# Fifteen expert tiles per layer: eleven of 256 rows and four of 128, or eight of 256 and seven of 128

**Profile.** One profiled execution on the slowest core, in us unless ns is written; L12 is line 12 of the kernel. 1 busy time (PEld: TensorE's weight loads), 2 busy tenths in 40 slices (PEclk: granted clock), 3 DMA queues, 4 the chain that ended last, 5 costly groups with the idle time before them and its releaser, 6 DMA issues.

```text
span 3988.5 us, 109528 instructions
## 1 busy us (share of the span) xinstructions
PE 3867.1 (97%) x42801; PEld 2437.4 (61%) x42801; DVE 2956.2 (74%) x3827; ACT 2767.8 (69%) x5702; POOL 1061.5 (27%) x1794
## 2 busy tenths in 40 slices
PE   7999999999999999999999999999999999999988
PEld 5555556655665656557865565566556665558845
DVE  7888888888888888883058888888888888772065
ACT  2777777777777777774257777777777777663255
POOL 4121112211222235441044333333434331120021
PEclk9999999999999999999999999999999999989999
DMA  5333323333332344336644334333334333236522
GB/s 172 69 80 85 73 72 89 89 72 94 81 83 78 95 106 115 99 97 200 215 103 113 86 91 105 91 98 97 97 95 109 95 80 80 65 92 202 194 60 86
DMA packets 277172, 409.02 MB, mean 103 GB/s; under 512 B 65066, under 2 KB 191474, under 8 KB 263794
## 3 DMA queue, kind: packets, MB, share of 16 engines
q1 hardware_dynamic: 273582, 393.62, 36.9%
q0 software_dynamic: 3072, 8.39, 0.7%
HBM read 265.87 MB, written 123.31 MB: 98 GB/s over the span
## 4 chain that ended last, share of the span: by engine, by line
PE 51%; ACT 2%; DVE 2%; issue 1%; POOL 1%; DMA 0%; another core or an unknown queue 0%; ACTq 0%; DVEq 0%; SPq 0%; POOLq 0%
PE ps_acc L1260 14%; PE ps_r L1197 10%; PE ps_p L1229 9%; PE ps_p L1385 5%; PE ps_r L1397 5%; PE ps_r L1321 2%; ACT probs L1078 2%; PE ps_r L1202 1%; DVE part_max L1591 1%; PE ps_r L1306 1%; PE ps_p L1223 1%; PE ps_r L1316 1%; PE ps_r L1307 1%; PE ps_r L1308 1%; PE ps_p L1236 1%
## 5 line engine op out<-in xcount | busy, mean ns | idle before, releaser
L1591 DVE TENSOR_REDUCE part_max<-ps_p 128x2 f32<-128x1024 f32 (+3 forms) x2560 | 2624.0, 1060 | 609.7 <-PE ps_p L1229 402.0
L1078 ACT ACTIVATE probs<-ps_r 128x512 f32<-128x512 f32 (+1 forms) x4608 | 2335.4, 575 | 712.6 <-PE ps_r L1197 440.3
L1197 PE MATMUL ps_r<-q_stack,k_stack 54*128 54x512 f32 (+3 forms) x5120 | 1386.1, 394 | 49.3 <-ACT probs L1078 36.2
L1229 PE MATMUL ps_p<-k_stack,q_stack 52*128 52x512 f32 (+3 forms) x5120 | 1253.3, 429 | 26.0 <-DVE part_max L1591 22.4
L1260 PE MATMUL ps_acc<-probs,v_head 128*17 128x256 f32 x19456 | 1154.1, 363 | 5.7 <-ACT probs L1078 4.4
L1197 PEld LDWEIGHTS ps_r<-q_stack,k_stack 54*128 54x128 f32 x5120 | 737.0, 188 | 283.3 <-ACT probs L1078 228.0
L1260 PEld LDWEIGHTS ps_acc<-probs,v_head 128*17 128x17 f32 x19456 | 491.9, 97 | 477.0 <-issue 228.1
L1229 PEld LDWEIGHTS ps_p<-k_stack,q_stack 52*128 52x128 f32 x5120 | 560.6, 186 | 296.3 <-DVE part_max L1591 152.2
L1202 PE MATMUL ps_r<-id,mk 64*128 64x64 bf16 x3598 | 285.3, 195 | 0.0
L1700 DVE COPY xf<-ps_r 128x256 f32<-128x256 f32 x52 | 22.1, 425 | 349.1 <-PE ps_r L1397 349.1
L1029 POOL TENSOR_TENSOR bk<-bk,y_sb 128x256 f32<-128x256 f32 x104 | 76.4, 734 | 697.8 <-ACT y_sb L1129 697.7
(11 more groups left out here) (191 smaller groups left out, 3179.2 us busy)
## 6 DMA issues: line engine op xcount, KB each, us to landing
q_stack<-parts SPq DMA_DIRECT2D x378, 128.0 KB
k_stack<-parts SPq DMA_DIRECT2D x378, 128.0 KB
parts<-pa SPq DMA_DIRECT2D x128, 256.0 KB
parts<-pb SPq DMA_DIRECT2D x128, 256.0 KB
probs<-w_dram SPq DMA_DIRECT2D x30, 1024.0 KB, 5.8
o_sums<-acc_sb SPq DMA_DIRECT2D x1008, 17.0 KB
swp<-tmp SPq DMA_DIRECT2D x128, 128.0 KB, 2.9
bk<-recips SPq DMA_DIRECT2D x58, 256.0 KB
```

Of the source, the lines that this page charges most:

```text
L1078: act.activation(probs[:, at % PBUF, u, 0:w], block_bank(g, n, u)[:, 0:w], ACT.Exp)\
L1197: mm = pe.matmul(bank[:, col:col + QW - q0], ks[s][r, kb * P:(kb + 1) * P], qs[s][r, qt * QW + q0:(qt + 1) * QW], start=fresh, stop=True, ...
L1229: mm[u] = pe.matmul(banks[:, u, col:col + w], qs[s][r, qb * P:(qb + 1) * P], ks[s][r, kc * QW:kc * QW + w], start=fresh, stop=True, skip_g ...
L1591: mm = dve.tensor_reduce(part_max[:, :, qb, kc], ps_p[:, p1_banks(g, n), col:col + w], AX_X, ALU.max)
```

**Starting point.**

| | before |
|---|---|
| time, median of 3 runs | 3949.17 us (3946.05 to 3955.8) |
| profiled execution, its own time | 3990.67 us |
| its span in the profile | 3988.5 us |
| TensorE matmul busy | 3867.1 us (97%) |
| VectorE busy | 2956.2 us (74%) |
| ScalarE busy | 2767.8 us (69%) |
| GpSimd busy | 1061.5 us (27%) |
| expert stages on TensorE | 1833.55 to 2019.12 us and 3609.86 to 3795.43 us |

**Reference program.**

```python
SL, BS, HS, FF, E, TOPK = (512, 2, 256, 1024, 8, 2)
xf = x.reshape(-1, hs)
flat_idx = expert_indices.reshape(-1)
order = jnp.argsort(flat_idx)
tok = order // top_k
tokens_per_expert = jnp.bincount(flat_idx, length=n_exp).astype(jnp.int32)
xs = xf[tok]
h = jax.nn.gelu(jax.lax.ragged_dot(xs, w1, tokens_per_expert), approximate=False)
ys = jax.lax.ragged_dot(h, w2, tokens_per_expert)
ys = ys * flat_w[order][:, None]
out = jnp.zeros_like(xf).at[tok].add(ys)
...
x = x + _L0_attn_a_ref(_layernorm(x, axis=-1), ...)
x = x + _L0_ffn_ref(_layernorm(x, axis=-1), ...)
x = x + _L0_attn_b_ref(_layernorm(x, axis=-1), L0_attn_b_W_KQV, L0_attn_b_W_O)
x = x + _L0_ffn_ref(_layernorm(x, axis=-1), ...)
```

**Modification.** Eight tiles have 256 rows and seven have 128, in turn (a wide one first); there are still 15. The slots for rows fall from 11 x 256 + 4 x 128 = 3328 to 8 x 256 + 7 x 128 = 2944. When the wide tiles run out, two narrow tiles that are free, taken from the end, hold what a wide one would have held, so the routing table has more operations. The sorted rows are zeroed in 23 pieces of 128 rows in place of 13 of 256.

```diff
-WIDE, NARROW = 11, 4
+WIDE, NARROW = 8, 7
...
-ZERO_PIECES = ROW_SLOTS // ET
+ZERO_PIECES = ROW_SLOTS // P
...
     for i in range(ETILES):
-        found.append(next(narrow) if i % 3 == 0 and 0 < i <= 3 * NARROW else next(wide))
+        found.append(next(narrow) if i % 2 else next(wide))
...
-                    to = xs[i * ET:(i + 1) * ET, :].rearrange("(a b) d -> a (b d)", b=L // D)
+                    to = xs[i * P:(i + 1) * P, :].rearrange("(a b) d -> a (b d)", b=L // D)
...
-                    sp.dma_start(to, zero.broadcast_to([ET * D // L, L])).then_inc(xs_zeroed, 16)
+                    sp.dma_start(to, zero.broadcast_to([P * D // L, L])).then_inc(xs_zeroed, 16)
...
-                yield from done(dve.tensor_tensor(rest_of, rest_of, narrow_of, ALU.mult))
...
-                yield from done(dve.tensor_tensor(before, before, over_tiles(rest_of), ALU.mult))
-                yield from done(dve.tensor_tensor(rank, rank, before, ALU.add))
+                yield from done(dve.tensor_tensor(before, before, over_tiles(narrow_of), ALU.mult))
                 yield from done(dve.tensor_tensor(rank, rank, over_tiles(base_of), ALU.add))
+                yield from done(dve.tensor_scalar(ranks, rank, float(WIDE * ET), float((NARROW - 2) * P), ALU.is_ge, ALU.mult))
+                for i in range(1, NARROW // 2):
+                    yield from done(dve.tensor_scalar(totals, rank, float((WIDE + i) * ET), float(-2 * ET), ALU.is_ge, ALU.mult))
+                    yield from done(dve.tensor_tensor(ranks, ranks, totals, ALU.add))
+                yield from done(dve.tensor_tensor(totals, over_tiles(rest_of), ranks, ALU.subtract))
+                yield from done(dve.tensor_tensor(totals, totals, before, ALU.mult))
+                yield from done(dve.tensor_tensor(rank, rank, ranks, ALU.add))
+                yield from done(dve.tensor_tensor(rank, rank, totals, ALU.add))
...
                 for e in range(E):
-                    for cols, to in ((slice(0, WIDE), tiles_to), (slice(WIDE, ETILES), narrow_to)):
+                    for cols, to in ((slice(0, WIDE), tiles_to), (slice(WIDE, ETILES), narrow_to),
+                                     (slice(ETILES, ETILES + NARROW), tiles_to)):
...
+                odd, paired = expert_f[:, WIDE:ETILES], expert_f[:, ETILES:ETILES + NARROW]
+                yield from done(dve.tensor_scalar(paired, paired, float(-E), 1.0, ALU.add, ALU.mult))
+                yield from done(dve.scalar_tensor_tensor(out=paired, in0=odd, scalar=float(E), in1=paired,
+                                              op0=ALU.is_ge, op1=ALU.mult))
+                yield from done(dve.tensor_tensor(odd, odd, paired, ALU.add))
```

More of the change, by code:

```diff
@@ L28 @@
 ET = 2 * P
-WIDE, NARROW = 11, 4
+WIDE, NARROW = 8, 7
 ETILES = WIDE + NARROW
 ROW_SLOTS = WIDE * ET + NARROW * P
-ZERO_PIECES = ROW_SLOTS // ET
-assert ROW_SLOTS % ET == 0
+ZERO_PIECES = ROW_SLOTS // P
 def rows_needed():
@@ L43, in rows_needed @@
         small = sum(1 for r in rests if 0 < r <= P)
-        worst = max(worst, whole + sum(1 for r in rests if r > P) + max(0, small - NARROW))
+        pairs = max(0, NARROW - small) // 2
+        worst = max(worst, whole + sum(1 for r in rests if r > P) + max(0, small - NARROW) - pairs)
     return worst
@@ L442, in build @@
             (table_scratch(5 * E * J + i * E, E) for i in range(9))
-        choice, slot_f, expert_f, ramp = (table_scratch(6 * E * J + i * J, n) for i, n in enumerate((J, J, ETILES, ETILES)))
+        choice, slot_f, expert_f, ramp = (table_scratch(6 * E * J + 2 * i * J, n)
+                                          for i, n in enumerate((J, J, ETILES + NARROW, ETILES + NARROW)))
         bv_cols, bo_bc = scratch(8, KD * P).rearrange("p (k n) -> p k n", k=KD), scratch(9, D)
@@ L1672, in routing_table @@
                     yield from done(mm)
+                odd, paired = expert_f[:, WIDE:ETILES], expert_f[:, ETILES:ETILES + NARROW]
[3 more added lines that the diff above has]
+                yield from done(dve.tensor_tensor(odd, odd, paired, ALU.add))
                 yield from done(dve.tensor_scalar(expert_f, expert_f, float(E - 1), 1.0, ALU.min, ALU.mult))
-                dve.tensor_copy(expert_of[:, :], expert_f).then_inc(table_ready, 1)
+                dve.tensor_copy(expert_of[:, :], expert_f[:, 0:ETILES]).then_inc(table_ready, 1)
             for j in AHEAD + NEXT_ROWS:
@@ L1773 @@
         "ramp_in": np.ascontiguousarray(np.broadcast_to(
-            np.concatenate([np.arange(WIDE), np.arange(NARROW)]).astype(np.float32), (P, ETILES))),
+            np.concatenate([np.arange(WIDE), np.arange(NARROW), WIDE + (NARROW - 1 - np.arange(NARROW)) // 2])
+            .astype(np.float32), (P, ETILES + NARROW))),
         "e_w": g["L0_ffn_expert_weights"], "e_idx": g["L0_ffn_expert_indices"],
```

**After the run.** Run time went down by 0.83%.

| | before | with the change |
|---|---|---|
| time, median | 3952.49 us (4 runs, 3946.05 to 3965.81) | 3924.51 us (4 runs, 3914.19 to 3928.22) |
| ratio, 95% interval | | 0.9917 (0.9899 to 0.9934) |
| profiled execution: own time, span | 3990.67, 3988.5 us | 3924.12, 3922.3 us |
| TensorE matmul busy | 3867.1 us | 3808.2 us |
| first expert stage | 185.57 us | 167.66 us |

The ratio is worth 33 us (26 to 40) of the 3952 us; the medians lie 28 us apart. It is a gain, but smaller than forecast. The span of the first profile of before was a poor measure of it: that execution took 40 us more than the timed ones. The lengths of the stages, from the first w1 multiplication to the end of the last w2 multiplication in the chain of waits, aren't touched by that.

The account below looks back on a forecast made before the run. The prediction took TensorE to bound the expert stages, with all tiles computed whatever the routing. Its sum was 3949.2 - 42.2 (three halves fewer per stage) + 1 (zeroing and vector operations) = 3908 us, between 3900 and 3919.

Parts of the forecast that it names:

- The price of a half: Expert stages: each half costs about 7.04 us on TensorE; 26 halves become 23, saving 21.1 us per stage, 42.2 us overall.
- The turning: Expert stages, TensorE turning the next tile's rows: some 0.13 us per half, on top of 6.91 us.
- a small price of its own: Narrow tiles in the expert stages: claimed to cost half a wide one, with no fixed cost per tile to see.
- the start of the stage: Tile 2's weights queue behind a 1 MB load, wanted 7 us sooner; a wait up to 3 us per layer possible.
- The 1 us for the longer table and the ten more zeroing transfers: Attention loop: ten added zeroing transfers and about a dozen small vector operations, taken as 1 us.
- The starting point: Time of the kernel before, taken as 3949.2 us, from which the forecast gain was subtracted.
- The way to the other side: Loads lag narrow tiles; TensorE waits about 3.3 us before 14 later tiles, ending near 3960 us; no separate chance given.

**Why the prediction was wrong.**

The forecast was 3908 us, 41 us under before, between 3900 and 3919; measured were 3924.5 us and 33 us (26 to 40). The direction and the mechanism were right, the size was too large.

**The price of a half was right.** The prediction took 7.04 us per half of 128 rows and three halves fewer per stage, 21.1 us. With a wide tile in second place and nothing late, the stages took 164.6 us against 185.6: 21.0 us each. Its parts were a little off and cancel. The turning is 0.22 us per half, where the prediction said 0.13, and a narrow tile does have a small price of its own, which it said wasn't to be seen: its w1 multiplication takes 3.57 us, 0.11 more than half of 6.91.

**The step that failed is the start of the stage.** The prediction said that tile 2's weights "are now wanted 7 us sooner" and that a wait of up to 3 us per layer was possible, but put nothing for it into the sum. Two things were wrong in it. First, not the weights but the rows of tile 2 (the third) were late. TensorE turns the next tile between the two multiplications of the present one, so the rows of tile 2 are needed in the middle of tile 1, and they stand in the queue behind its first weights. Second, the wait could have been worked out from the trace of before. There, the rows were issued at 1843.90 us and landed about 10.1 us later, at 1854.0; the turning that needs them began at 1854.78. The slack was 0.8 us. With a narrow tile 1 the turning falls due 3.4 us sooner after the start of the stage (17.8 us in place of 21.2), because that tile's w1 multiplication takes 3.57 in place of 6.91 us. 3.4 less 0.8 is 2.6 us; measured were 2.4 and 2.7 us in the first stages of two profiles. In the second stage of before the slack was 1.6 us, which leaves 1.8 us; measured were 1.4 and 2.6.

**The main cause of the measured outcome** is thus that three wide tiles per stage became narrow ones, which is worth 42.0 us in both stages together, less the waits at the start of the stages: these fell from 185.57 to 167.66 and 168.00 us, which is 35.5 us. Of the 6.5 us that are missing, TensorE stood idle 4.1 us for the rows of the third tile (2.74 and 1.39) and 1.6 us for w2 of the first tile of the second stage, which landed only 0.1 us before its multiplication began. The last has nothing to do with narrow tiles, since none comes before it, and was 0.28 us when the same kernel was run again. But it may belong to the longer table or the zeroing: in the second stage all four profiles of kernels with them have it (1.60, 0.54, 0.28 and 0.26 us) and issue that load 1.76 to 1.77 us after the start of the stage, and the four without, the kernel before among them, have none and issue it after 1.62 to 1.65 us. What links the two isn't shown. Some 0.8 us aren't idle time and aren't traced to a cause. Loading the rows ahead of a 1 MB load and of that tile's weights removed the wait for them (164.78 and 165.33 us) and brought the time to 3913.6 us, from 3921.1 us on the same chip; a wide tile in second place removed it as well (164.55 and 165.04 us).

**The 1 us for the longer table and the ten more zeroing transfers** isn't settled, beyond the wait of 0.3 to 1.6 us in the second stage that only kernels with them have. Without both, the kernel was 2.9 us (error 3.5) faster at equal clock with the wait in place, and 1.5 us (4.1) faster with the wait removed. Both lean the same way, neither is clear of zero, and the stretch that holds this work had the same mean, 1837.2 us, over four profiles with it and four without. The added vector operations are 18, not "about a dozen".

**The starting point was off by 3.3 us.** The median of before was 3949.2 us in its first three runs and 3952.5 us with the fourth. The time follows the granted clock averaged over a run, 3.0 us for each 0.001, and a range of 19 us around a sum of which one term was open was too narrow for that. Of the 16.5 us between forecast and median, 3.3 are this and 6.5 the start of the stages; the other 6.7 us are the scatter of the runs and perhaps the table, and aren't split here. Against the interval of the gain, 26 to 40 us, the forecast gain of 41 us misses by little, and the 6.5 us at the start of the stages are enough to close that.

**The way to the other side didn't come.** Loads that fall behind narrow tiles would have left a wait before each narrow tile. From tile 2 on there is none: the stage's mean rate rose from 203 to 221 GB/s, and the DMA engines moved 377 GB/s over the 10 us in which they were full and TensorE waited. The sum for this way doesn't come out either: 14 waits of 3.3 us on top of 3908 end at 3954 us, not 3960.

**What to carry to other kernels.**

When a tile in a double-buffered pipeline becomes shorter, list every load by the instruction that first needs it, not by its tile, and compare landing and need in the trace of before: a load with 0.8 us to spare becomes a wait when its need moves 3.4 us forward. The start of a stage is the place to look, since the queue was fullest there (the DMA engines were busy 85% of the first tile of before and 56% of the third); small loads that are needed early belong ahead of large ones that are needed late. A profile whose span is far from the timed runs is to be compared stage by stage, and timed runs that differ by 0.3% are best compared at equal granted clock. A wait of TensorE can cost more than its length: 2.88 us of it were followed once by a clock of 0.50 and 1.4 us more.

**What the runs showed of the hardware.**

At full granted clock the same stage repeats to 0.01 us: 185.57, 185.57, 185.58 and 185.57 us in two profiles of before. The scatter of the timed runs of before, 3943.6 to 3961.0 us on one chip and 3940.2 to 3957.8 us on another, must then lie in the attention stretches, as far as two profiles can tell; the clock was 0.95 over the last 193 us of the first profile of before, and that stretch took 178 us in the second, at 1.00.

When a small load landed was set by what stood ahead of it in the queue, not by its size. 256 KB issued behind 2 MB took 8.7 to 10.6 us in ten stages, and 128 KB at the same place 9.3 to 10.0 us in four; 256 KB issued ahead of them took 6.5 and 7.0 us.

After one wait of 2.88 us TensorE's granted clock was 0.50 for 1.9 us and back at 1.00 within 3.6 us, which cost 1.4 us; after waits of 2.74, 2.61, 2.42 and 2.38 us it was 1.00. It is a single case.
